# A dense third mixture of experts beside the attention's gathers, in a graph network of eight layers

## The diff under test

All four experts of the sixth layer are computed for every node, by TensorE and ScalarE in the phase in which GpSimd gathers edge rows. Outputs of experts 0 and 3 stay on chip; those of 1 and 2 are stored, and loaded again in `finish`. The gates are made dense in `finish` (`gates = one*w_one + two*w_two`), and the next norm adds four gated tiles where it added two gathered ones. `send_to_experts`, `run_experts` and `Combine` are no longer called for this layer. ScalarE takes the exponentials of the attention's batches behind units 7, 10, 14, 17, 21, 24 and 26 of 28, the last batch's behind all of them. In the fifth layer the 24 sends of the first sum are gone from there, so that the second sum sends 24 more; `lanes_of` moves from step 20 to 26 of 32, `segments` from 22 to 27, and the three parts of `ends_of` from steps 27 to 29 to behind the loop.

```diff
@@ Reach.on_vector
-        if step == LANES_STEP + 2:
+        if step == LANES_STEP + 1:
             self.segments(dve, st)
-        for i in range(3):
-            if step == ENDS_STEP + i:
+        if step == len(CELL_STEPS):
+            for i in range(3):
                 self.ends_of(dve, st, i)
...
-FOLD_STEP, LANES_STEP, ENDS_STEP = 2, 20, 27
+FOLD_STEP, LANES_STEP = 2, 26
@@ dense_sum, VectorE, behind the loop
                     sums(n)
+            if aside is not None:
+                aside.on_vector(dve, len(CELL_STEPS))
@@ layer_norm
         for q, (first, n) in enumerate(quads()):
+            if gated:
+                combine.add_quad(dve, first, n)
             row_statistics(dve, st, x, stats, mean, root, spare, range(first, first + n),
-                           lambda t: combine.add(dve, t)).then_inc(asked, 1)
+                           None if gated else lambda t: combine.add(dve, t)).then_inc(asked, 1)
@@
+class DenseExperts:
...
+        self.units = [(x, n) for x in range(self.e) for n in range(len(CHUNKS))]
...
+    def load(self, eng, x):
+        h = x % 2
+        eng.dma_start(self.w1[h], self.w1_dram[x].rearrange("(k p) f -> p k f", p=LANES)).then_inc(self.first[h], 16)
+        eng.dma_start(self.w2[h], self.w2_dram[x].rearrange("(k p) f -> p k f", p=LANES)).then_inc(self.second[h], 16)
+        eng.dma_start(self.b2[self.row(x), :], self.b2_dram[x:x + 1, :]).then_inc(self.third[h], 16)
...
+    def on_tensor(self, pe):
+        def outputs(g):
+            x, n = self.units[g]
+            pe.wait_ge(self.written, self.m * (g + 1))
...
+            for j, t in enumerate(self.tiles(n)):
+                q = x * NT + t
+                if q >= 3:
+                    pe.wait_ge(self.taken, q - 2)
+                out = self.ps_o[0:P, q % 3, 0:D]
+                pe.matmul(out, self.ones[self.row(x), 0:P], self.b2[self.row(x), :], start=True, stop=False)
+                for m in range(self.m):
+                    last = pe.matmul(out, self.h[:, g % 2, m, j * P:(j + 1) * P], self.w2[x % 2][:, m, :], start=False,
+                                     stop=(m == self.m - 1))
+                last.then_inc(self.summed, 1)
+
+        for g, (x, n) in enumerate(self.units):
...
+            for m in range(self.m):
+                u = g * self.m + m
+                if u >= 4:
+                    pe.wait_ge(self.written, u - 3)
+                for k in range(DK):
+                    last = pe.matmul(self.ps_h[:, u % 4, 0:cols], self.w1[x % 2][:, k, m * LANES:(m + 1) * LANES],
+                                     self.yt[:, k, at:at + cols], start=(k == 0), stop=(k == DK - 1))
+                last.then_inc(self.multiplied, 1)
+            if g:
+                outputs(g - 1)
+        outputs(len(self.units) - 1)
...
+    def on_scalar(self, act, between):
+        act.wait_ge(self.biases, 16 * self.e)
+        for g, (x, n) in enumerate(self.units):
...
+            for m in range(self.m):
+                u = g * self.m + m
+                act.wait_ge(self.multiplied, u + 1)
+                act.activation(self.h[:, g % 2, m, 0:cols], self.ps_h[:, u % 4, 0:cols], ACT.Gelu,
+                               bias=self.b1[:, x, m:m + 1]).then_inc(self.written, 1)
+            if g:
+                self.take(act, g - 1)
+                before = self.units[g - 1][0]
+                if n == 0 and before + 2 < self.e:
+                    self.load(act, before + 2)
+            between(g)
+        self.take(act, len(self.units) - 1)
...
+class Gated:
...
+    def add_quad(self, dve, first, n):
...
+            for t in range(first, first + n):
+                if i:
+                    dve.wait_ge(self.added, done + (i - 1) * n + t - first + 1)
+                dve.scalar_tensor_tensor(self.target[:, t, :], self.kept[x][:, t, :], self.gates[:, t, x:x + 1],
+                                         self.target[:, t, :], ALU.mult, ALU.add).then_inc(self.added, 1)
...
+EXPS_AT = (7, 10, 14, 17, 21, 24, 26)
@@ attention_scores, SyncE, ScalarE and TensorE
+                experts.on_sync(sp, nc)
...
+                def between(unit):
+                    if unit in EXPS_AT:
+                        exp(EXPS_AT.index(unit))
+
+                experts.on_scalar(act, between)
+                for b in range(len(EXPS_AT), len(BATCHES)):
+                    exp(b)
...
+                experts.on_tensor(pe)
                 pe.wait_ge(chained, 1)
@@ finish
+                gated.load(sp)
...
+                st.done(tt(one, one, over(w_one, GE), ALU.mult))
+                st.then(tt(two, two, over(w_two, GE), ALU.mult))
+                st.then(tt(gates, one, two, ALU.add))
@@ residual_layers
         dense_sum(nc, "L2g_sum1", c, Arena(arena, TMP_AT, ROW_AT), adjacent, y, features=agg_t, scale=inv_row,
-                  beside=(order, 1, 24), aside=NumberingInSum(order, 1, 0, 7, 3))
+                  aside=NumberingInSum(order, 1, 0, 7, 3))
...
-        combine = sparse_experts("L2f", GE, a, Arena(arena, LATER_AT, YT_AT), one, two, w_one, w_two, x,
-                                 [(w["L2_ffn_W1"], w["L2_ffn_b1"])], (w["L2_ffn_W2"], w["L2_ffn_b2"]), ACT.Gelu)
+        experts = DenseExperts(experts_at, yt, kept, pair_results, row_bias, c["ones"],
+                               [w["L2_ffn_" + n] for n in ("W1", "b1", "W2", "b2")])
+        combine = Gated(nc, ctx, kept, experts, [acc, node(LATER_AT)], gates, x)
```

More of the change, by code:

```diff
@@ L1247, in layer_norm @@
     a = a or Arena(arena, TMP_AT)
+    gated = type(combine) is Gated
     stats = a.take(NT, 6, rows=P) if known is None else known
@@ L2156, in _, with __init__, rows_of, begin @@
             st.all()
+class DenseExperts:
+    def __init__(self, a, yt, kept, table, rows_b2, ones, w):
+        self.yt, self.kept, self.table, self.b2, self.ones = yt, kept, table, rows_b2, ones
+        self.w1_dram, self.b1_dram, self.w2_dram, self.b2_dram = w
+        self.e, _, f = self.w1_dram.shape
+        self.m = f // LANES
+        self.w1 = [a.take(DK, f) for _ in range(2)]
+        self.w2 = [a.take(self.m, D) for _ in range(2)]
+        self.b1 = a.take(self.e, self.m)
+        self.h = a.take(2, self.m * CHUNK).rearrange("p h (m c) -> p h m c", m=self.m)
+        self.ring = a.take(4, D, rows=P)
+        self.units = [(x, n) for x in range(self.e) for n in range(len(CHUNKS))]
+        self.out = [x for x in range(self.e) if kept[x] is None]
+        self.pairs = [(t, min(2, NT - t)) for t in range(0, NT, 2)]
+    def rows_of(self, x):
+        i = self.out.index(x)
+        return self.table[i * N:(i + 1) * N, :].rearrange("(t p) d -> p t d", p=P)
+    def begin(self, ph):
+        self.biases = ph.sem("expert_biases_loaded")
+        self.first, self.second, self.third = ([ph.sem(f"expert_{s}_loaded{h}") for h in range(2)]
+                                               for s in ("weights", "last_weights", "last_bias"))
+        self.multiplied, self.written, self.summed, self.taken = (
+            ph.sem("expert_" + s) for s in ("multiplied", "hidden_written", "outputs_summed", "outputs_taken"))
+        self.stored = [ph.sem(f"expert_outputs_stored{h}") for h in range(2)]
+        self.ps_h = ph.psum("hidden", [LANES, 4, 512])
+        self.ps_o = ph.psum("out", [LANES, 3, 512])
+    def tiles(self, n):
+        at, cols = CHUNKS[n]
+        return range(at // P, (at + cols) // P)
+    def row(self, x):
+        return slice(32 * (x % 2), 32 * (x % 2) + 1)
+    def load(self, eng, x):
[3 more added lines that the diff above has]
+        eng.dma_start(self.b2[self.row(x), :], self.b2_dram[x:x + 1, :]).then_inc(self.third[h], 16)
+    def on_sync(self, sp, nc):
+        self.load(sp, 0)
+        with nc.allow_non_contiguous_dma(reason="columns of biases"):
+            for x in range(self.e):
+                sp.dma_start(self.b1[:, x, :], self.b1_dram[x].rearrange("(m p) -> p m", p=LANES)).then_inc(self.biases, 16)
+        self.load(sp, 1)
+    def on_tensor(self, pe):
+        def outputs(g):
+            x, n = self.units[g]
+            pe.wait_ge(self.written, self.m * (g + 1))
+            if n == 0:
+                pe.wait_ge(self.second[x % 2], 16 * (x // 2) + 16)
+                pe.wait_ge(self.third[x % 2], 16 * (x // 2) + 16)
+            for j, t in enumerate(self.tiles(n)):
[9 more added lines that the diff above has]
+        for g, (x, n) in enumerate(self.units):
+            at, cols = CHUNKS[n]
+            if n == 0:
+                pe.wait_ge(self.first[x % 2], 16 * (x // 2) + 16)
+            for m in range(self.m):
[9 more added lines that the diff above has]
+        outputs(len(self.units) - 1)
+    def take(self, act, g):
+        x, n = self.units[g]
+        for t in self.tiles(n):
+            act.wait_ge(self.summed, x * NT + t + 1)
+            of = self.ps_o[0:P, (x * NT + t) % 3, 0:D]
+            if self.kept[x] is not None:
+                act.copy(self.kept[x][:, t, :], of).then_inc(self.taken, 1)
+                continue
```

(81 more changed lines are left out.)

## What the kernel has to compute

```python
h = (x_flat @ W_gat).reshape(M, HEADS, NUM_EXPERTS)
e = jax.nn.leaky_relu(a_src[src] + a_dst[dst], negative_slope=0.2)
e_max = jax.ops.segment_max(e, dst, num_segments=M)
ee = jnp.exp(e - e_max[dst])
alpha = ee / (denom[dst] + 1e-16)
agg = jax.ops.segment_sum(h[src] * alpha[:, :, None], dst, num_segments=M) + b_gat
scores = _layernorm(agg, ln_gamma, ln_beta).reshape(M, HEADS, NUM_EXPERTS).mean(1)
topk_s, topk_i = jax.lax.top_k(scores, TOP_K)        # TOP_K = 2 of 4
w = jax.nn.softmax(topk_s, axis=-1)
for ei in range(NUM_EXPERTS):
    g = jnp.where(topk_i == ei, w, 0.0).sum(-1)
    hh = jax.nn.gelu(x @ W1[ei] + b1[ei], approximate=False)   # 256 -> 512
    out = out + g[..., None] * (hh @ W2[ei] + b2[ei])          # 512 -> 256
```

## Where the time went without the edit

| what | before |
|---|---|
| median of 3 runs | 5250.41 us (5244.6 to 5260.72) |
| the profiled execution's own time | 5263.19 us |
| its span | 5261.4 us |
| mean granted TensorE clock | 0.869 |
| PE, PEld busy | 3277.4 us (62%), 2363.1 us (45%) |
| DVE, ACT busy | 1934.8 us (37%), 615.6 us (12%) |
| POOL busy | 2654.7 us (50%) |
| HBM read, written | 379.43 MB, 143.57 MB |

### Profiler output for the unedited kernel

How to read it: one execution, slowest core, us unless ns; L and a number is a source line. 1 busy time by engine, 2 the same in 40 slices (tenths; PEclk the granted TensorE clock), 3 DMA queues, 4 the chain that set the end, 5 groups by cost and what they waited for, 6 DMA issues and landing times. The chain is left out here.

```text
span 5261.4 us, 42582 instructions
## 1 busy us (share of the span) xinstructions
PE 3277.4 (62%) x14652; PEld 2363.1 (45%) x14652; DVE 1934.8 (37%) x3565; ACT 615.6 (12%) x1131; POOL 2654.7 (50%) x2030
## 2 busy tenths in 40 slices
PE   4523002998897195898989689860000967983990
PEld 3423000443345174786644367750000856872880
DVE  8956000323345564204768223431111025330005
ACT  0000000004444032001200000000000320001330
POOL 2877886666676664676100567637765022004005
PEclk9999999999998597999999899975555988986995
DMA  8223544542212285441044004411112653414773
GB/s 310 1 25 98 134 116 101 148 102 17 17 1 31 61 215 145 151 147 40 1 157 145 12 10 165 141 35 19 21 16 69 213 161 131 148 51 124 216 218 87
DMA packets 471090, 525.64 MB, mean 100 GB/s; under 512 B 253945, under 2 KB 395395, under 8 KB 460054
## 3 DMA queue, kind: packets, MB, share of 16 engines
q1 hardware_dynamic: 246374, 370.36, 21.7%
q0 software_dynamic: 183168, 46.88, 10.0%
q10 hardware_dynamic: 41392, 106.37, 5.3%
HBM read 379.43 MB, written 143.57 MB: 99 GB/s over the span
## 5 line engine op out<-in xcount | busy, mean ns | idle before, releaser
L374 POOL DMA_INDIRECT attention_edges_by_digit<-arena x562 | 603.1, 1073 | 631.4 <-DVEq L367 404.8
L734 POOL DMA_INDIRECT edge_weights<-arena x392 | 659.1, 1681 | 371.8 <-DMA edge_weights<-arena 208.3
L734 POOL DMA_INDIRECT edge_counts<-arena x392 | 633.7, 1617 | 225.7 <-issue 136.4
L1054 DVE TENSOR_TENSOR arena<-arena 128x2500 f32<-128x2500 uint16 (+2 forms) x128 | 346.0, 2703 | 575.8 <-PE L0g_sum_sum L989 183.1
L1847 POOL DMA_INDIRECT arena<-results_by_expert,arena x150 | 194.4, 1296 | 671.5 <-issue 427.3
L989 PE MATMUL L0g_sum_sum<-arena 125*128 125x500 f32 (+1 forms) x700 | 267.1, 542 | 418.4 <-DVE arena L1054 418.4
L1412 PE MATMUL L0g_mlp_out<-arena 128*128 128x500 f32 (+1 forms) x1008 | 385.7, 545 | 55.5 <-DVE arena L1366 42.9
L989 PEld LDWEIGHTS L0g_sum_sum<-arena 125*128 125x128 f32 x700 | 125.4, 191 | 555.7 <-DVE arena L1054 418.5
L2217 POOL DMA_INDIRECT arena<-gat_src_rows,arena x282 | 271.2, 962 | 163.9 <-issue 163.9
L1412 PEld LDWEIGHTS L0g_mlp_out<-arena 128*128 128x128 f32 x1008 | 182.2, 192 | 259.0 <-issue 246.2
L993 PE MATMUL L2g_sum_sum<-arena 125*125 125x256 f32 x1250 | 274.9, 384 | 33.2 <-DVE arena L1054 33.2
(11 more groups left out here) (437 smaller groups left out, 5104.6 us busy)
## 6 DMA issues: line engine op xcount, KB each, us to landing
arena<-edge_counts SPq DMA_DIRECT2D x240, 625.0 KB, 5.0
arena<-in_L_ffn_w SPq DMA_DIRECT2D x84, 512.0 KB, 4.2
edge_weights<-arena ACTq DMA_DIRECT2D x25, 1562.5 KB, 5.4
edge_counts<-arena ACTq DMA_DIRECT2D x24, 1562.5 KB, 34.4
arena<-edge_weights SPq DMA_DIRECT2D x30, 1250.0 KB, 5.6
arena<-in_L_ffn_W SPq DMA_DIRECT2D x56, 512.0 KB, 4.1
arena<-rows_by_expert SPq DMA_DIRECT2D x98, 256.0 KB, 3.6
results_by_expert<-arena ACTq DMA_DIRECT2D x98, 256.0 KB, 4.2
```

Of the source, the lines that this page charges most:

```text
L374: pool.indirect_dma_start(table, bass.IndirectOffsetOnAxis(ap=self.slot[k][:, t:t + 1].bitcast(U32), axis=0), self.rec[k][:, t:t + 1], Non ...
L734: pool.indirect_dma_start(self.tables[k], bass.IndirectOffsetOnAxis(ap=self.idx[:, t:t + 1].bitcast(U32), axis=0), self.val[:, t:t + 1], N ...
L1054: dve.tensor_tensor(cells[:, k % n_f, 0:w], raw[:, k % n_raw, 0, 0:w], raw[:, k % n_raw, 1, 0:w], ALU.add).then_inc(converted, 1)
```

## On the chip

The kernel now needs 5.2% less time.

| what | after |
|---|---|
| median of 4 runs | 4974.34 us (4961.96 to 4984.01) |
| before, median of 4 runs, the same chip | 5247.51 us (5240.71 to 5260.72) |
| ratio, with its 95% interval | 0.9475 (0.9455 to 0.9494) |
| the profiled execution's own time, its span | 4972.14 us, 4970.3 us |
| mean granted TensorE clock | 0.911 |

The account below looks back on a forecast made before the run. The prediction took the kernel as a chain of stages, each bound by one engine, the attention's scores by GpSimd's gathers. Its terms, -318 - 33 + 15 + 8 = -328 us from 5250 us, gave 4922 us, range 4890 to 4965.

Parts of the forecast that it names:

- 318 us: Third MoE, from the send's first VectorE instruction to the combining norm's start: 318 us removed, all on the path.
- Waiting for the two stored experts may cost a few microseconds.: At the next norm: waiting for the two stored experts to be loaded may cost a few microseconds.
- about 190 us at full clock: Dense experts beside the attention's gathers: about 190 us at full clock for all four, 380 us at half.
- should hide: Dense experts' work on TensorE should hide behind GpSimd's gathers in the attention, which give 435 us.
- May slow the gathers by 8 us: Attention's gathers: weights, stores and interleaved exponentials may slow them by 8 us.
- The next norm is an even trade: Next norm: 50 more gated adds, 24 us, against VectorE's 30.4 us of waiting for gathered rows, which ends.
- 33 us: Fifth layer's first SAGE sum: 24 sends disappear there, saving 33 us with their end of stage.
- Plus 15 us: Second sum: sends return in GpSimd's queue, the stall moves later, counting ends shows behind the loop; half the sends' time.
- The way to slower: ScalarE's order makes experts and exponentials alternate at half clock, adding 380 us, about 5302 us; slower by over 0.3%: chance 0.01.

## Review

### Why the prediction was wrong, by 52 us

The forecast was 4922 us, 328 below the kernel before, in a range from 4890 to 4965; measured were 4974.

- **Main cause of the measured gain: the send, the routed tiles and the gathers of their results are gone.** The forecast put 318 us for it. That stretch is gone in full, since nothing of it is left. From the last gather of attention sums to the norm's first weighted add it was 348.9 us before and is 67.5 after. So 281 us came out; with the reload of the stored experts left out the stretch was 27.6 us, and 321 came out. The price of what was removed was right, and a new wait took some 40 us of it back.
- **First step that failed: "Waiting for the two stored experts may cost a few microseconds."** It costs some 40. These are the outputs of experts 1 and 2, 6.4 MB, loaded again ahead of the norm. VectorE idles 42.7 us ahead of its first gated add, which comes when the norm's bias has landed, behind the norm's weights and the reload in SyncE's queue. (The norm also begins 9 us late, as SyncE is held 25 us issuing the two reloads; without that hold the stretch from the last gather of sums to the add was 1.2 us shorter.) With the reload left out and all else kept, that wait was 4.8 us and the kernel 38 us faster. It isn't the queue: with one reload on ScalarE's queue the rate stayed at 120 GB/s and the time was not told apart (4971 us). It is the shape: in parts of 112 and 13 partitions instead of 125 the same bytes moved at 220 GB/s, the wait fell to 20.3 us and the time by 24. The Trainium skill (DMA: Bandwidth & Descriptors, "Why a DMA increments its semaphore by 16 and not by 1") says that such a transfer runs on the largest number of engines up to 16 that divides the slowest dimension of both its access patterns; for 125 partitions that is 5. The traces agree: at 125 partitions 5 to 7 packets were in flight at once at a DMA share of 0.34, and with the split mostly 16 to 20 at a share of 1.12; which engines worked no run here shows. The same page's section "Rules for kernel authors" adds that spreading transfers over issuing engines gains no bandwidth, which the run on two queues bears out.
- **Second step that failed: the price of the dense experts, "about 190 us at full clock", so that they "should hide" in 435 us.** The stage before listed 448 records for 224 products (28 tiles with eight hidden products each), two a product, and the forecast priced a product by one record; it also took a bias product for as cheap as the others. Measured at full clock: 175.4 us for 224 hidden products (0.78 each), 199.9 for 400 output products (0.50), 69.2 for 100 one-row bias products (0.69). TensorE worked almost without a break from 3479 to 3905 us, 426 us, against 393 us of gathers. The 435 us were a misreading too: they added all of GpSimd's idle time by that row to its busy time, and 78.3 us of it lay ahead of the first gather, while 37 us of other GpSimd work in between were not counted; from the first gather to the last it had been 393.0 us before as well. The mechanism, hiding behind GpSimd, held for all but the end: the stretch from the last edge gather to the first sums gather grew from 11.0 to 43.6 us. With the 100 bias products left out it was 12.5 us, with the same exponentials and gathers, and the kernel was 39 us faster. The last two exponentials of the attention were placed behind the last expert units, so TensorE's length fell on the path; whether another place would have hidden it was not tried.
- **The two together account for the miss.** They cost some 40 and 33 us, more than the 52 missing; the smaller terms below, most of which came out better than forecast, give the rest back. With the reload split and the bias products left out in one kernel it took 4915 us, 67 less than the kernel after; in the traces the two stretches fell by 53.4 us, and 12.7 us more lie in a norm that neither edit touches.
- **"May slow the gathers by 8 us": it didn't.** They took 393.0 and 393.2 us, with experts' weights and stores beside them.
- **"The next norm is an even trade": a little better.** From its first weighted add to the next sum it took 101.7 us before, 92.4 after. VectorE is never made to wait for rows, and 16 adds in a row take 6.42 us (0.40 each), where pairs took 1.00.
- **"33 us" less behind the fifth layer's first sum, where 24 sends of GpSimd were taken out: held**, 311.3 to 277.9 us. **"Plus 15 us" in the second: mis-sized by 6**, 300.5 to 309.6. The stall did move rather than go: VectorE waited 24.6 us for the data of `lanes_of` before, 14.0 after, and TensorE then idles 21.6 us, against 4.9 before, while the ends of the nodes' edges are counted behind the loop. With the old places of sends, lanes and ends put back in the new kernel, both stretches went back (311.2 and 299.2 us); the time rose by 7 us, too little to be told from none.
- **The way to slower**, experts and attention alternating, didn't come: VectorE did wait 210.1 us in all for exponentials that ScalarE took at fixed units, but the gathers took their 393 us all the same, so that only the wait at the last two batches was on the path. The granted clock was 1.00 in every slice from 3500 us to the experts' end, not half.

Sum of the stretches: -281.4 (third experts) + 32.6 (end of the edge gathers) - 9.3 (next norm) - 33.4 (first sum) + 9.1 (second sum) + 3.2 (the norm ahead of the gathers) + 0.2 (the gathers) = -279 us in the traces, against -328 forecast.

### What to carry to other kernels

Price work that is to hide behind another engine by elapsed time over products of the program, not over records of the trace: here f32 products show as two records each, and the hidden work became the longer one by 33 us. Ask of every transfer that the change adds where it lands and how many partitions it spans: 125 partitions moved at 121 GB/s, 112 and 13 at 220, and 6.4 MB of it stood ahead of the 256 KB of weights that the next phase waited for. And a transfer issued at the end of a phase can hold the phase's end by the issue itself, here by 9 us, which cost next to nothing only because the transfer landed later still. Work that another engine waits for at fixed places, as the last two exponentials here, puts the length of the hidden work on the path.

### What the runs showed of the hardware

- Two queues with one transfer of 125 partitions each gave together the rate of one, 120 GB/s, at a DMA share of 0.34; the split into 112 and 13 gave 220 GB/s at a share of 1.12 (packets overlap). In flight at once were 5 to 7 packets in the first case and mostly 16 to 20 in the second. That makes an estimated 24 GB/s an engine in the first and 14 in the second, if 5 and 16 of them worked; what slows it is open.
- SyncE was held 25.3 us issuing two transfers of 3125 KB on its own queue, but 1.0 us when the other was on ScalarE's queue, although the data took as long. The next issue, of 256 KB of weights, then held it 25.8 and 29.8 us; with no reload ahead of it, 0.4 us.
- A product with one row of weights (L2227, 1x125) took 0.69 us of TensorE, more than the 0.50 us of one with 128 rows and the same 256 columns. So 100 bias additions cost 69 us.
- The norm ahead of the attention took 22.5, 32 or 35.2 us in different executions, with the same instructions; what decides between them no run here shows. In the first slice below, of the kernel after, TensorE has the lower clock, 1.2 GHz; in the second, of the kernel that loads one stored expert on ScalarE's queue, the full 2.4 GHz. In both it had been idle for over 20 us before:

```profile
3442.00:3453.00 11.00, 11.00 (x55) 11.00 (x54) 4.88 (x19) 3.46 (x6) 0.00 (x0) 0.50 0.16 5
```

```profile
3460.00:3468.00 8.00, 8.00 (x78) 8.00 (x76) 5.07 (x22) 3.37 (x8) 0.00 (x0) 1.00 0.15 20
```

Such a difference of 12.7 us is half of the 24 us that putting the sends back was to show, and is why the time of that run says less than its stretches. It also stands between the traces of the kernel after and of both kernels with the split reload.
